# An attention and mixture-of-experts kernel: the expert loop of TensorE's program rolled into a loop over slots

## The chip, the cores and the metric

The kernel runs on one core of one Trainium2 chip. The metric is the time of one execution on the device in microseconds. A core has five engines, each with its own sequencer that takes instructions in program order: PE (TensorE, matrix multiplication; PEld is its weight load), DVE (VectorE), ACT (ScalarE), POOL (GpSimd) and SP (SyncE, which here only starts DMAs). Engines wait for each other through semaphores. A small q behind an engine's name means its sequencer.

## The reference

Two layers, each cross-attention followed by a mixture-of-experts block, over x of 2 x 1024 rows of 256 numbers. The attention reads a context of 154 rows. Each of the four parts is added to x:

```python
x = x + _L0_xattn_ref(_layernorm(x, axis=-1), ctx_1024, ctx_1024, mask_BxSxS2_ik0, L0_xattn_wq, ...)
x = x + _L0_ffn_ref(_layernorm(x, axis=-1), L0_ffn_gate_w, L0_ffn_wg, L0_ffn_wu, L0_ffn_wd)
x = x + _L1_xattn_ref(_layernorm(x, axis=-1), ctx_1024, ctx_1024, fside_BxSxS2_0, ...)
x = x + _L1_ffn_ref(_layernorm(x, axis=-1), L1_ffn_Wg, L1_ffn_W1, L1_ffn_W2)
```

The diff touches the two expert parts. Layer 0 has 8 experts with a hidden width of 1024, layer 1 has 8 with 512. Each row goes to its two best experts; an expert computes act(x Wg) * (x Wu), then multiplies by Wd, and the result is added to the row with the gate's weight. The number of rows of an expert is known only when the kernel runs.

## The kernel before, in words

The rows of x are normalised, routed, and scattered into a DRAM buffer `rows`, where each expert has a region. The host is not in the loop: DVE counts the rows of each expert and writes a small table of integers to SBUF, `table[0]` for layer 0 and `table[1]` for layer 1. A block is 256 rows of one expert; the last block of an expert may be half filled, 128 rows. The table holds each expert's first and last block, and at `TB_PACKED + e` a single number that packs three: the first block, the end, and whether the last block is half filled.

The function `experts(l)` in TensorE's program (from line 882) runs a layer's experts. Blocks are numbered through all experts. `turn_block(g)` waits for the rows of block g, loaded by a DMA that ACT issues, and transposes them with 8 matmuls (L899). `one_block(g, wh, wl, width)` multiplies by the gate and up columns in pairs of 128 columns (4 pairs in layer 0, 2 in layer 1; L651), transposes the next block, then multiplies the hidden values by the down weights. All weights and rows are held as a high and a low fp16 part, so each product is three matmuls. ACT applies the activation, DVE multiplies and splits the hidden values (L1742, L1747), ACT scales the result (L1239), POOL adds it to the rows in DRAM by an indirect DMA. DVE also copies the turned block (L1718) that PE's next block waits for at L909.

Before the first block, PE reads all 8 packed numbers of the layer into registers (L936). The loop over the experts, `for e in range(E)`, is a Python loop, so each of the 8 experts of both layers has its own code. In it a hardware loop `Fori(first, end)` (L942) runs over the expert's blocks; two hardware conditions (L944, L946) choose between a body for the half width (128 rows) and one for the full width. So an expert has two bodies: 128 + 152 matmuls in layer 0 and 68 + 80 in layer 1, each with its weight load. At an expert's start PE waits on `w_ready0` or `w_ready1`, which says that the expert's weights are in SBUF in both parts.

The weights of an expert lie in one of `l.slots` places: 2 in layer 0, 4 in layer 1. SP loads them in pieces of 128 x 1024, ACT makes the high part (L1089) and DVE the low part (L1732) beside the blocks of an expert before. The programs of DVE, ACT, POOL and SP already have hardware loops over the experts. `wait_counted` (L318) waits on a semaphore against a number that is held in a register, and then increments a semaphore that nothing reads.

In the rows of the profile, an ISA row of the program's order shows as FUSED_REGOPS (register arithmetic) or SEQ_ASSERT (the range check of a read number), TENSOR_LOAD is the read of the table, and ALU_OP and COMPARE_BRANCH are the counting and the branches of the loops.

Of the kernel before, what the change touches and what calls it, by code (L numbers as in the profile page):

```python
# [22 lines left out]
P = 128  # L23
# [5 lines left out]
E = 8  # L29
# [12 lines left out]
BLK = 256  # L42
# [4 lines left out]
TB_PACKED = 64  # L47
PACK = 32
# [24 lines left out]
def two_layers(nc, a, out):  # L73
    with ExitStack() as ctx:
# [5 lines left out]
        def S(name):  # L80
            if name not in sems:
                sems[name] = ctx.enter_context(nc.semaphore(name))
            return sems[name]
# [234 lines left out]
        def wait_counted(eng, sem, value):  # L318

            eng.wait_ge(sem, value)  # L320
            eng.sem_inc(S("counted"), 1)
# [327 lines left out]
        def _(pe):  # L649
            def mm(o, l, r, start, stop, **kw):  # L650
                return pe.matmul(o, l, r, start=start, stop=stop, **kw)  # L651
# [238 lines left out]
            def experts(l):  # L890


                r, tb, pairs = l.r, table[l.n], l.pairs

                def turn_block(g):
                    pe.wait_ge(S(r + "_xraw"), g * 16 + 16)
                    for hf in range(2):
                        for part in range(4):
                            last = pe.transpose(psh[:, 6, part * BLK + hf * P:part * BLK + (hf + 1) * P],  # L899
                                                x_raw[:, hf, part * P:(part + 1) * P], identh[:, :])  # L900
                    last.then_inc(S(r + "_xbT_ps"), 1)

                def one_block(g, wh, wl, width):


                    pe.wait_ge(S(r + "_xbT"), g + 1)
                    for j in range(pairs):

                        pe.wait_ge(S(r + "_h32"), g * pairs + j + 1)  # L909
                        for which, col in enumerate((l.gate_col, l.up_col)):  # L910
                            for i in range(2):
                                o = ps[:, 2 * (j % 2) + which, i * BLK:i * BLK + width]
                                for kc in range(KC):
                                    at = col(kc, 2 * j + i)
                                    mm(o, wh[:, at:at + P], xbT[:, 0, kc, 0:width], kc == 0, False)
                                    mm(o, wh[:, at:at + P], xbT[:, 1, kc, 0:width], False, False)
                                    last = mm(o, wl[:, at:at + P], xbT[:, 0, kc, 0:width], False, kc == 1)
                            last.then_inc(S(r + "_gu_ps"), 1)
                    turn_block(g + 1)
                    pe.wait_ge(S(r + "_y"), g + 1)  # L920
                    for c in range(l.hc):
                        if c % 2 == 0:
                            pe.wait_ge(S(r + "_h"), g * pairs + c // 2 + 3)
                        at = l.down_at + c * D
                        for hf in range(width // P):
                            o, tk = ps[:, 4 + hf, 0:D], slice(hf * P, (hf + 1) * P)
                            mm(o, h_hi[:, c, tk], wh[:, at:at + D], c == 0, False)
                            mm(o, h_hi[:, c, tk], wl[:, at:at + D], False, False)
                            last = mm(o, h_lo[:, c, tk], wh[:, at:at + D], False, c == l.hc - 1)
                    last.then_inc(S(r + "_down"), 1)  # L930


                pe.sem_inc(S(r + "_xbT_ps"), 1)
                pe.sem_inc(S(r + "_down"), 1)
                pe.wait_ge(S(r + "_table"), 1)
                packed = [pe.value_load(tb[0:1, TB_PACKED + e:TB_PACKED + e + 1], min_val=0, max_val=PACK * 2 * PACK) for e in range(E)]  # L936
                turn_block(0)
                for e in range(E):
                    first, end, half = packed[e] // (2 * PACK), packed[e] // 2 % PACK, packed[e] % 2
                    pe.wait_ge(S(f"w_ready{l.n}"), (e + 1) * len(l.chunks))  # L940
                    wh, wl = l.w(e % l.slots)[:, 0, :], l.w(e % l.slots)[:, 1, :]
                    with pe.Fori(first, end) as g:  # L942

                        with pe.If(g + half >= end):  # L944
                            one_block(g, wh, wl, P)
                        with pe.If(g + half < end):  # L946
                            one_block(g, wh, wl, BLK)

            def fold_keys():

# [18 lines left out]

            fold_keys()  # L970
            experts(L[0])

            def project_weighed_values():
# [89 lines left out]
            route_positions(L[1], 3)  # L1063
            route_counts(L[1])
            experts(L[1])


# [858 lines left out]
```

## Time and profile before

| | us |
|---|---|
| median of 3 runs | 933.9 |
| lowest and highest | 932.14, 935.36 |
| the profiled execution | 932.14 |
| its span in the trace | 930.4 |
| PE busy (share of the span) | 703.6 (76%) |
| DVE busy | 560.9 (60%) |
| ACT busy | 399.3 (43%) |
| POOL busy | 312.3 (34%) |

The stages in the order of the trace: layer 0's attention and routing up to about 283 us, layer 0's experts to 607, layer 1's attention and routing to 734, layer 1's experts to 914, and the last results until 930.4. The tables of waits say for whom an engine stood idle; "issue" there is idle time in which the engine waited for nothing that the profile shows. The sequencer's own instructions, such as reads of the table and branches, do not count as busy time, but their durations and starts are recorded. The clock column gives the granted share of TensorE's clock: 1.00 is 2.4 GHz and 0.50 is 1.2 GHz.

### The profile page before, as it was taken

The numbers are of one execution on the slowest core, as the hardware profiler recorded it, in microseconds if no ns is written. First come the engines' busy times: TensorE is split into PE (matmuls) and PEld (weight loads), VectorE is DVE, ScalarE is ACT, GpSimd is POOL, SyncE is SP. The second block draws the span as 40 slices with busy tenths as digits, with TensorE's granted clock in tenths as the row PEclk, the third lists the DMA queues.
The fourth block names the chain that finished last, engine by engine and source line by source line (L and its number), as shares of the span: only waits on it lengthen the run. The fifth ranks groups of instructions, "written<-read, shape, count | busy, mean of one in ns | idle before, by whom it ended". The sixth has DMA issues, their size and how long they took to land. (4 is left out here: it accounts for less than half of the span.)

```text
span 930.4 us, 19131 instructions
## 1 busy us (share of the span) xinstructions
PE 703.6 (76%) x6266; PEld 554.1 (60%) x6278; DVE 560.9 (60%) x1403; ACT 399.3 (43%) x716; POOL 312.3 (34%) x317
## 2 busy tenths in 40 slices
PE   5658787987746999999979999967530378787882
PEld 4323545553645888888868878955310267666772
DVE  7787785877574456475554646447986155546441
ACT  1145565766334345454554444424221235535331
POOL 7415101335375223221320213210477123332442
PEclk8898897978777999999998999978655599999997
DMA  4661305203256425263445334130124544554332
GB/s 134 136 122 38 58 0 141 77 13 122 82 168 205 126 36 147 59 163 106 95 116 158 81 97 102 33 108 24 58 97 155 178 114 120 117 125 105 52 60 38
DMA packets 68419, 92.25 MB, mean 99 GB/s; under 512 B 14442, under 2 KB 54435, under 8 KB 68348
## 3 DMA queue, kind: packets, MB, share of 16 engines
q1 hardware_dynamic: 41788, 63.37, 23.2%
q0 software_dynamic: 14592, 16.24, 10.1%
q10 hardware_dynamic: 11968, 11.72, 4.6%
q8 instruction: 42, 0.69, 0.3%
q14 instruction: 29, 0.24, 0.1%
HBM read 64.21 MB, written 29.87 MB: 101 GB/s over the span
## 5 line engine op out<-in xcount | busy, mean ns | idle before, releaser
L1742 DVE TENSOR_TENSOR keys<-probs,ps 128x512 f32<-128x512 f32 x122 | 83.1, 686 | 196.7 <-PE ps L651 102.1
L651 PE MATMUL ps<-keys,slot 128*128 128x256 f16 (+1 forms) x1440 | 148.8, 265 | 16.5 <-DVE keys L1718 7.6
L651 PE MATMUL ps<-keys,probs 128*128 128x256 f16 (+1 forms) x1488 | 140.6, 256 | 15.7 <-issue 10.7
L651 PEld LDWEIGHTS ps<-keys,slot 128*128 128x128 f16 x1440 | 128.2, 100 | 36.1 <-issue 17.8
L651 PEld LDWEIGHTS ps<-keys,probs 128*128 128x128 f16 x1488 | 124.3, 99 | 30.8 <-issue 15.8
L573 POOL DMA_INDIRECT attended<-keys,row_to x42 | 69.1, 1644 | 160.8 <-ACT keys L1239 140.1
L1227 ACT ACTIVATE probs<-ps 128x512 f32<-128x512 f32 x122 | 71.9, 598 | 73.3 <-PE ps L651 69.2
L1239 ACT ACTIVATE keys<-ps,carried 128x256 f32<-128x256 f32 x80 | 33.6, 471 | 161.3 <-issue 77.8
L1231 ACT CAST probs<-keys 128x512 f16<-128x512 f32 x122 | 74.9, 614 | 26.8 <-DVE keys L1742 26.0
L1747 DVE TENSOR_TENSOR probs<-keys,probs 128x512 f16<-128x512 f32 x122 | 83.8, 687 | 3.0 <-ACT probs L1231 1.1
L1661 DVE TENSOR_TENSOR probs<-expo,probs 128x512 f16<-128x512 f32 x80 | 61.9, 784 | 32.6 <-ACT probs L1149 32.3
L651 PE MATMUL ps<-slot,probs 128*128 128x256 f16 x636 | 73.9, 273 | 10.0 <-DVE probs L1747 10.0
L573 POOL DMA_INDIRECT out_x<-keys,row_to x38 | 58.9, 1549 | 63.5 <-ACT keys L1239 57.7
L651 PE MATMUL ps<-probs 128*128 128x256 f16 x612 | 71.1, 273 | 8.3 <-DVE probs L1747 8.3
L651 PEld LDWEIGHTS ps<-slot,probs 128*128 128x128 f16 x636 | 60.1, 98 | 20.4 <-DVE probs L1747 13.8
L1146 ACT ACTIVATE expo<-ps 128x512 f32<-128x512 f32 x80 | 48.1, 602 | 50.6 <-PE ps L651 44.1
L651 PEld LDWEIGHTS ps<-probs 128*128 128x128 f16 x612 | 57.7, 98 | 18.3 <-DVE probs L1747 11.8
L569 POOL COPY row_to<-carried 128x2 int32 x40 | 12.6, 315 | 152.8 <-issue 53.2
L899 PE MATMUL ps<-identh,probs 128*128 128x128 f16 x336 | 26.6, 224 | 41.6 <-DMA probs<-rows 41.5
L1732 DVE TENSOR_TENSOR probs<-inbox,probs 128x1024 f16<-128x1024 f32 x36 | 43.3, 1221 | 13.4 <-ACT probs L1089 13.4
L1732 DVE TENSOR_TENSOR slot<-inbox,slot 128x1024 f16<-128x1024 f32 x33 | 40.1, 1236 | 15.2 <-ACT slot L1089 15.2
L1149 ACT CAST probs<-expo 128x512 f16<-128x512 f32 x80 | 49.0, 618 | 0.0
(266 smaller groups left out, 1152.1 us busy)
## 6 DMA issues: line engine op xcount, KB each, us to landing
inbox<-in_W SPq DMA_DIRECT2D x24, 512.0 KB, 5.3
probs<-rows ACTq DMA_DIRECT2D x44, 260.0 KB, 2.9
inbox<-in_wg SPq DMA_DIRECT2D x16, 512.0 KB, 4.7
inbox<-in_wu SPq DMA_DIRECT2D x16, 512.0 KB, 5.0
inbox<-in_wd SPq DMA_DIRECT2D x16, 512.0 KB, 4.3
rows<-zeros SPq DMA_DIRECT2D x16, 260.0 KB, 3.1
x<-in_x SPq DMA_DIRECT2D x4, 512.0 KB, 7.2
q_out<-queries SPq DMA_DIRECT2D x8, 256.0 KB, 2.1
```

The lines of the kernel that those rows point to most:

```text
L573: pool.indirect_dma_start(out=l.sums, out_offset=bass.IndirectOffsetOnAxis(ap=row_to[:, hf:hf + 1], axis=0), in_=yb[:, hf, :], in_offset=N ...
L651: return pe.matmul(o, l, r, start=start, stop=stop, **kw)
L899: last = pe.transpose(psh[:, 6, part * BLK + hf * P:part * BLK + (hf + 1) * P], x_raw[:, hf, part * P:(part + 1) * P], identh[:, :])
L1146: act.activation(e_ring[:, u % 4, :], ps[:, 4 + u % 2, :], ACT.Exp, scale=float(DK) ** -0.5).then_inc(S("a0_exp"), 1)
L1149: act.copy(p_hi[:, u - 1, :], e_ring[:, (u - 1) % 4, :]).then_inc(S("a0_phi"), 1)
L1227: act.activation(s_act[:, j % 2, :], ps[:, 2 * (j % 2), :], l.act).then_inc(S(r + "_s"), 1)
L1231: act.copy(h_hi[:, 2 * j - 2:2 * j, :].rearrange("p c t -> p (c t)"), h32[:, (j - 1) % 2, :]).then_inc(S(r + "_hh"), 1)
L1239: ins = act.activation(yb[:, hf, :], ps[:, 4 + hf, 0:D], ACT.Identity, scale=carried[:, bass.ds(g, 1), hf, 0:1].rearrange("p b d -> p (b d)"))
L1661: dve.tensor_tensor(p_lo[:, u, :], e_ring[:, u % 4, :], p_hi[:, u, :], ALU.subtract).then_inc(S("a0_plo"), 1)
L1732: dve.tensor_tensor(w[:, 1, at:at + CH], stage[:, n % STAGES, :], w[:, 0, at:at + CH], ALU.subtract).then_inc(S(f"w_ready{l.n}"), 1)
L1742: dve.tensor_tensor(h32[:, j % 2, :], s_act[:, j % 2, :], ps[:, 2 * (j % 2) + 1, :], ALU.mult).then_inc(S(r + "_h32"), 1)
L1747: dve.tensor_tensor(h_lo[:, 2 * j - 2:2 * j, :].rearrange("p c t -> p (c t)"), h32[:, (j - 1) % 2, :], h_hi[:, 2 * j - 2:2 * j, :].rearran ...
```

## The change

Only TensorE's `experts(l)` is changed. The loop over the 8 experts becomes a hardware loop over `E // l.slots` turns, with the slots of a turn written out: 4 turns of 2 experts in layer 0, 2 turns of 4 experts in layer 1. The slot of the weights is so still fixed in the code. The packed number is no longer read for all experts ahead of the first block but for each expert at its start, with an index from the loop's register. The wait for the weights is now against a number worked out from that register, through `wait_counted`. The bodies of a block are the same.

```diff
--- before.py
+++ after.py
@@ -933,18 +933,19 @@
                 pe.sem_inc(S(r + "_xbT_ps"), 1)
                 pe.sem_inc(S(r + "_down"), 1)
                 pe.wait_ge(S(r + "_table"), 1)
-                packed = [pe.value_load(tb[0:1, TB_PACKED + e:TB_PACKED + e + 1], min_val=0, max_val=PACK * 2 * PACK) for e in range(E)]
                 turn_block(0)
-                for e in range(E):
-                    first, end, half = packed[e] // (2 * PACK), packed[e] // 2 % PACK, packed[e] % 2
-                    pe.wait_ge(S(f"w_ready{l.n}"), (e + 1) * len(l.chunks))
-                    wh, wl = l.w(e % l.slots)[:, 0, :], l.w(e % l.slots)[:, 1, :]
-                    with pe.Fori(first, end) as g:
-
-                        with pe.If(g + half >= end):
-                            one_block(g, wh, wl, P)
-                        with pe.If(g + half < end):
-                            one_block(g, wh, wl, BLK)
+                with pe.Fori(0, E // l.slots) as pr:
+                    for slot in range(l.slots):
+                        packed = pe.value_load(tb[0:1, bass.ds(pr * l.slots + slot + TB_PACKED, 1)], min_val=0, max_val=PACK * 2 * PACK)
+                        first, end, half = packed // (2 * PACK), packed // 2 % PACK, packed % 2
+                        wait_counted(pe, S(f"w_ready{l.n}"), (pr * l.slots + slot + 1) * len(l.chunks))
+                        wh, wl = l.w(slot)[:, 0, :], l.w(slot)[:, 1, :]
+                        with pe.Fori(first, end) as g:
+
+                            with pe.If(g + half >= end):
+                                one_block(g, wh, wl, P)
+                            with pe.If(g + half < end):
+                                one_block(g, wh, wl, BLK)
 
             def fold_keys():
 
```

All fences of order below are of PE. First, the head of layer 0's experts. In the kernel before (the last two of the eight reads, the 8 transposes, and the start of the first expert's loop):

```order
L936 TENSOR_LOAD table
L936 ISA x2
L936 TENSOR_LOAD table
L936 ISA x2
L899 MATMUL ps<-identh,probs 128x128 [waits r0_xraw]
L899 MATMUL ps<-identh,probs 128x128 x7
L942 ISA [waits w_ready0]
L942 UNCONDITIONAL_BRANCH
L942 ISA
L944 COMPARE_AND_BRANCH
L906 REGISTER_ALU
```

In the changed kernel:

```order
L899 MATMUL ps<-identh,probs 128x128 [waits r0_xraw,r0_table]
L899 MATMUL ps<-identh,probs 128x128 x7
L937 UNCONDITIONAL_BRANCH
L937 ISA
L939 TENSOR_LOAD table
L939 ISA x2
L320 ISA
L943 ISA [waits w_ready0]
L943 UNCONDITIONAL_BRANCH
L943 ISA
L945 COMPARE_AND_BRANCH
L906 REGISTER_ALU
```

The reads stood ahead of the transposes; now one read stands behind them, ahead of the wait for the weights.

Second, the step from the first expert to the second in layer 0. Before (from the last 11 matmuls of the full-width body):

```order
L651 MATMUL ps<-slot,probs 128x256 x11
L946 UNCONDITIONAL_BRANCH
L942 REGISTER_ALU
L942 COMPARE_AND_BRANCH
L942 ISA [waits w_ready0]
L942 UNCONDITIONAL_BRANCH
L942 ISA
L944 COMPARE_AND_BRANCH
L906 REGISTER_ALU
L909 ISA [waits r0_xbT]
```

In the changed kernel:

```order
L943 REGISTER_ALU
L943 COMPARE_AND_BRANCH
L939 ISA
L939 TENSOR_LOAD table
L939 ISA x2
L320 ISA
L943 ISA [waits w_ready0]
L943 UNCONDITIONAL_BRANCH
L943 ISA
L945 COMPARE_AND_BRANCH
L906 REGISTER_ALU
L909 ISA [waits r0_xbT]
```

The index, the read, the two register instructions behind it and the number for the wait came in between the end of the block loop and the wait for the weights. The counting semaphore's increment is not shown by this listing.

Third, the end of the second expert's code in layer 0. Before, the code of the third expert follows:

```order
L651 MATMUL ps<-probs 128x256 x11
L946 UNCONDITIONAL_BRANCH
L942 REGISTER_ALU
L942 COMPARE_AND_BRANCH
L942 ISA [waits w_ready0]
L942 UNCONDITIONAL_BRANCH
L942 ISA
L944 COMPARE_AND_BRANCH
L906 REGISTER_ALU
```

In the changed kernel the outer loop closes there, and behind it stand the matmuls of layer 1's attention:

```order
L651 MATMUL ps<-probs 128x256 x11
L947 UNCONDITIONAL_BRANCH
L943 REGISTER_ALU
L943 COMPARE_AND_BRANCH
L937 REGISTER_ALU
L937 COMPARE_AND_BRANCH
L651 MATMUL ps<-qs,heads 128x256 [waits folded,ld_v1]
L651 MATMUL ps<-qs,heads 128x256
```

The whole program of PE has 5,032 matmuls before and 2,760 in the changed kernel; the other engines' programs are the same.

## Rows read from the trace of the kernel before

**Rows 1.** windows by stage: bounds, length, busy us (count) per engine, clock, DMA share, GB/s

```profile
283.00:607.00 324.00, 303.21 (x3057) 268.47 (x3058) 178.93 (x297) 154.21 (x253) 82.06 (x68) 0.97 0.42 107
...
734.00:914.00 180.00, 145.74 (x1456) 122.60 (x1456) 90.57 (x174) 77.02 (x131) 61.69 (x54) 0.98 0.43 95
```

**Rows 2.** waits of PE, layer 0's experts: total us, times, longest

```profile
PE ps L651 <- issue: 13.2, 8, 6.5
PE ps L899 <- DMA probs<-rows: 10.3, 1, 10.3
...
PE ps L651 <- DVE keys L1718: 0.9, 1, 0.9
```

**Rows 3.** waits of PE, layer 1's experts

```profile
PE ps L899 <- DMA probs<-rows: 31.2, 4, 29.9
PE ps L651 <- DVE probs L1747: 18.3, 24, 1.1
PE ps L651 <- DVE keys L1718: 9.7, 7, 1.5
PE ps L651 <- issue: 4.1, 5, 0.9
```

**Rows 4.** timeline of PE, layer 0's experts: start, length, instructions, idle before

```profile
347.53 10.65 PE L651 MATMUL ps<-keys,probs 128*128 128x256 f16 x96 [0.87 <-issue]
...
390.33 2.35 PE L651 MATMUL ps<-keys,slot 128*128 128x256 f16 x20 [0.87 <-issue]
392.98 8.47 PE L651 MATMUL ps<-keys,slot 128*128 128x256 f16 x76 [0.29 <-issue]
...
490.06 12.95 PE L651 MATMUL ps<-keys,probs 128*128 128x256 f16 x96 [6.51 <-issue]
...
535.19 0.61 PE L651 MATMUL ps<-keys,slot 128*128 128x256 f16 x4 [0.87 <-issue]
537.82 11.88 PE L651 MATMUL ps<-keys,slot 128*128 128x256 f16 x92 [2.02 <-issue]
```

**Rows 5.** timeline of PE, layer 1's expert 3 begins

```profile
805.22 5.41 PE L651 MATMUL ps<-keys,probs 128*128 128x256 f16 x48 [1.47 <-DVE keys L1718]
```

**Rows 6.** PE's sequencer, L936, L942: count, ns min/median/max, first and last start

```profile
L936 PEldq TENSOR_LOAD <-table x16: 295/314/701, 273.0 to 715.2; - x16
L936 PEldq FUSED_REGOPS  x16: 146/146/165, 273.6 to 715.6; - x16
L936 PEldq SEQ_ASSERT  x16: 18/18/28, 273.8 to 715.8; - x16
...
L942 PEldq FUSED_REGOPS  x56: 105/224/232, 285.4 to 906.4; - x56
...
L942 PEldq COMPARE_BRANCH  x40: 67/209/235, 302.9 to 913.4; - x40
```

**Rows 7.** PE's sequencer at a block's start, L906 and L909

```profile
L906 PEldq ALU_OP  x40: 36/36/45, 286.4 to 906.9; - x40
...
L909 PEldq FUSED_REGOPS  x40: 37/37/42, 287.2 to 907.0; - x40
```

**Rows 8.** DMA queues: span, 283:607, 734:914, then all queues of 405:424.

```profile
q8 instruction: 42, 0.69, 0.3%
...
q8 instruction: 18, 0.29, 0.4%
...
q8 instruction: 10, 0.16, 0.3%
...
q1 hardware_dynamic: 570, 2.07, 33.8%
q0 software_dynamic: 288, 0.26, 12.2%
q10 hardware_dynamic: 344, 0.34, 7.8%
```

**Rows 9.** windows, as rows 1: the clock after the 2.02 us idle

```profile
539.16:542.57 3.41, 3.41 (x19) 2.43 (x17) 0.69 (x1) 0.34 (x1) 1.77 (x2) 0.50 0.28 28
```

## The prediction

> **What bounds the kernel now.** I read the table by stage first. The two expert loops are 504 of the 930.4 us of the span, and PE is busy for 303.2 of 324 us in layer 0's and 145.7 of 180 us in layer 1's, at almost the full clock [rows 1]. So in layer 0 every microsecond in which PE stands still is a microsecond of the kernel. In layer 1 PE is idle a fifth of the time, but the table of PE's waits shows whom for: DVE, which itself waits for PE's last results [rows 3]; a delay of PE goes around that ring and isn't absorbed. Between the loops and after them stands other work, which the diff leaves alone.
>
> Then the waits of PE within layer 0: 13.2 us in 8 idles are put down to "issue", which is time in which PE waits for nothing but its own sequencer [rows 2]. The timeline shows the places. Where expert 1, 2, 4, 6 and 7 begins after a half-filled block, PE is idle for 0.87 to 0.89 us; 6.51 us are at the start of expert 5; 0.29 and 2.02 us lie inside the first block of expert 2 and of expert 6 [rows 4]. Expert 3 starts without an idle. Layer 1 has five more such idles, 4.1 us together [rows 3]. The sequencer walks the branches and register work between two experts while PE empties its queue, and where the last block is short, the queue is empty 0.87 us too soon. Whatever the change adds to that walk is then added to PE's idle in full.
>
> **What is added at an expert's start.** Each expert now has its own read of the table, where before the layer's 8 reads stood in a row ahead of the first block. A read of PE takes 314 ns, the register operation behind it 146, the range check 18; the last three start at 715.2, 715.6 and 715.8, so the group fills 0.62 us with its gaps [rows 6]. Behind it come a register instruction for the table's index, one for the counted wait, and a semaphore increment. A register instruction of PE takes 37 to 232 ns [rows 6, 7], with a gap behind it. PE's index and counted wait have no row of before; the least they can cost is nothing (if they overlap), the most two of the long 232 ns with gaps, 0.6 us. I take 0.4, near the 105 to 146 ns forms. **1.05 us per expert**, bounds 0.65 and 1.6 (with a read of 701 ns, the longest, now and then).
>
> What was removed costs nothing now: the 8 reads lay ahead of the first block, where PE waits for the first rows by DMA (10.3 us in layer 0, 29.9 in layer 1 [rows 2, 3]); that cover stays and nothing is won.
>
> **What of it is exposed**, expert by expert, layer 0 first:
> - First expert: PE waits for DVE's copy of the turned block, L1718 [rows 2]. The sequencer comes to it at 286.4 and goes on at 287.2 [rows 7], so some 0.7 are free: 0.35 exposed. Behind this wait stands only PE itself.
> - Experts 1 and 7: idle 0.87 to 0.89 already, so 1.05 each, 2.1.
> - Experts 2, 4, 6: 1.05, and the outer loop closes, a register operation and a branch of 209 ns [rows 6], 0.3 with gaps; from the second turn on the code was walked before, which may take 0.1 off a branch. 1.25 each, 3.75.
> - Expert 3 follows a full block, with no idle before. Between 0 and 1.05; I take 0.5.
> - Expert 5: PE waits 6.51 us for the weights' low parts (w_ready0). The read stands ahead of that wait: 0. Those weights are split beside expert 4's block, so their arrival moves with expert 4's start and swallows no earlier delay.
> Together 6.7 us.
> - Layer 1: 0.35 for the first; 1.05 each for experts 1, 2, 6 and 7; 1.25 for expert 4, where the outer loop closes. Experts 3 and 5 follow full blocks, and there PE is idle 1.47 us for DVE's copy [rows 5], which hides the walk: 0. Together 5.8 us.
>
> **What the loop gives back.** The rows of the instruction queue show 42 packets of 16 KB, and the count fits each piece of PE's code coming in once: 18 in layer 0's experts, 10 in layer 1's [rows 8]. So an expert is about 2.3 packets of code in layer 0 and 1.3 in layer 1. In the unrolled code a new piece must come in for nearly every expert, and the jump over the half-width body lands just at a piece's end: after 20 matmuls of expert 2 (0.29 us idle) and after 4 of expert 6 (2.02 us idle). In the second of these the clock falls behind the idle: from 539.16 for 3.41 us it was 0.50, 1.2 of 2.4 GHz [rows 9], and the 92 matmuls took 11.88 us where 96 at the full clock take 10.65 [rows 4], 1.7 us lost. If the loop's code stays in, both stalls go: 0.29 + 2.02 + 1.7 = **4.0 us back**. The instruction queue then shows some 24 packets. What is late next at expert 6 is the ordinary start idle.
>
> **The clock.** The new idles are about 0.87 + 1.05 = 1.9 us at six starts (the idles of layer 1 are 4.1 / 5 = 0.82 us now) and 2.1 to 2.2 at the four where an outer loop closes. The one idle of 2.02 us beside the 0.87 ahead of it cost a clock fall; 1.47 us idles in layer 1 did not. So new falls, each 1.7 us, are to be expected at some of them, none at others; I take one.
>
> **Sum.** 6.7 + 5.8 - 4.0 + 1.7 = +10.2 us. The profiled run took 932.1 us (span 930.4), the fastest of the three runs shown; their median is 933.9. 932.1 + 10.2 is 942.3, and 944.1 against the median; I say 943.0.
>
> **A rule that speaks against the change.** The part of before that bears on keeping code is 405 to 424 us: there PE jumps back from the end of expert 2's full-width body to the loop's head, runs the body again, and the queue table has only the three data queues, none of instructions [rows 8]. So at least the three pieces that the expert spans were kept. The Trainium skill, in "Runtime: NRT & Kernel Launch", section "Instruction fetch mechanics", says that a taken branch outside the current window of two pages forces a fetch before execution goes on, and that kernels prefer full unrolling for that. The trace disagrees with two pages for PE's loop of 2.3; it doesn't show a loop of 4.6 (two experts of layer 0) or 5.1 pieces (four of layer 1). If the page's window held, each of the four jumps back would stall, and the sum would be that of rival 2 instead of +10.2.
>
> **Rivals.**
> 1. More clock falls. The idles of 1.9 to 2.2 us cost a fall at five or more of the ten starts instead of one: 4 x 1.7 more, 949 us, up to 957. For it: the 2.02 us idle. Against: it had 0.87 us just ahead.
> 2. The loop's code is not kept. Each of four jumps back meets a missing piece, and the jump over the half-width body often a second. A miss cost 2.02 us of idle behind 4 matmuls, so about 2.8 without them, and 1.7 of clock: 4 x 4.5 = 18 us more, and up to 29. 958 to 970 us. For it: 4.6 and 5.1 pieces are more than was seen kept. Against: three pieces kept, and one more fetched ahead.
> 3. No change. In layer 1 PE's delay is swallowed: ACT and the scatter-adds of POOL set the pace there, and the starts only eat PE's idle fifth. Then 5.8 us fall away, and with no clock fall the sum is 6.7 - 4.0 = +2.7, 935 us. Against: in layer 1 PE waits for DVE and, once the first rows are in, 1.3 us for DMA [rows 3], nowhere for POOL.
> 4. Faster. The start idle is not the sequencer's walk but the wait for a result that PE itself calls for, and the read hides under it as it does at expert 5. Then only what comes back counts, -4.0 us: 928 to 930. It decides from the point where less than 0.3 us of the 1.05 is exposed at the ten starts. Against it: "issue" in the table of waits, and five idles alike within 0.02 us, which waits for data rarely are.
>
> **How the numbers follow.** My case (0 to 3 falls, 0.9 to 1.3 us per start: 939 to 948) 0.60; rival 1 0.12; rival 2 0.07; rival 3 0.12; rival 4 0.09. The range 934 to 952 leaves out rival 4, rival 2 and the end of rival 1. A change under 0.3% (2.8 us) can't be told from none: faster 0.08, same 0.12, slower 0.80. The own range of my case is 939 to 948.
>
> **What would show it.** In the profile of the changed kernel: PE idle 1.8 to 2.2 us by "issue" at the starts of experts 1, 2, 4, 6 and 7 of both layers; 16 reads of the table in PE's sequencer, spread over the loops; no idle inside the first blocks of experts 2 and 6 of layer 0; 24 or 25 instruction packets on that queue, none of them at a jump back. I am wrong if these starts show idles under 1.2 us, if packets come again at each turn, if the first blocks behind a start run at the lower clock in most places, or if layer 1's stage isn't longer by 4 to 8 us.

## The result, and the profile after

| | before | changed |
|---|---|---|
| median of 4 runs each, us | 933.14 (932.14 to 935.36) | 945.55 (942.73 to 950.69) |
| ratio over all recorded executions, with its 95% interval | 1 | 1.0155 [1.0109, 1.0202] |
| profiled execution, us (span) | 932.1 (930.4) | 953.17 (951.5) |
| first transpose of layer 0's experts starts at | 285.38 | 291.93 |

The medians of these four runs lie 12.4 us apart, where 9.1 were predicted (943.0 against the median of 933.9). The ratio rests on more executions, 21 of the changed kernel between 941.3 and 955.2 us with a median of 949.6; 1.55% of 933.1 us are 14.5 us. The profiled execution of the changed kernel is a long one: its first transpose of the experts already comes 6.5 us late, in front of which the change touches nothing. So its stages are compared, not its span.

The windows from the first transpose of a layer's experts to the end of the matmuls that follow, of the kernel before (bounds, length, busy us (count) of PE, PEld, DVE, ACT, POOL, clock, DMA share, GB/s; they are a little longer than those of [rows 1], since they run to the last matmul):

```profile
285.38:611.70 326.32, 307.91 (x3088) 271.93 (x3088) 179.09 (x298) 155.90 (x256) 81.17 (x67) 0.98 0.41 106
734.62:913.80 179.18, 145.71 (x1456) 122.60 (x1456) 90.48 (x173) 77.02 (x131) 61.69 (x54) 0.98 0.43 94
```

The same windows of the changed kernel:

```profile
291.93:625.80 333.87, 309.98 (x3088) 272.56 (x3088) 178.89 (x298) 156.00 (x257) 81.14 (x67) 0.97 0.39 102
749.55:934.90 185.35, 144.97 (x1456) 122.74 (x1456) 90.53 (x173) 76.74 (x131) 61.75 (x54) 0.98 0.42 94
```

Layer 0's experts take 7.55 us more: PE is busy 2.07 us longer for the same 3,088 matmuls, at a mean clock of 0.97 instead of 0.98, and idle 5.48 us longer. Layer 1's take 6.17 us more, with PE busy 0.74 us less and idle 6.91 longer. The two stages make 13.7 us. The idles are where they were expected. Waits of PE of the changed kernel in layer 0's experts (total us, times, longest), where [rows 2] has 13.2 by issue and 0.9 by L1718:

```profile
PE ps L651 <- issue: 17.1, 7, 6.5
PE ps L899 <- DMA probs<-rows: 9.6, 1, 9.6
...
PE ps L651 <- DVE keys L1719: 1.7, 1, 1.7
PE ps L651 <- DVE probs L1748: 0.5, 3, 0.2
```

And in layer 1's, where [rows 3] has 4.1 by issue:

```profile
PE ps L651 <- DVE probs L1748: 18.4, 23, 1.1
PE ps L651 <- DVE keys L1719: 10.2, 7, 1.5
PE ps L651 <- issue: 9.8, 5, 2.3
```

The waits for DVE in layer 1, 28.0 us before and 28.6 now, did not shrink: nothing swallowed the 5.7 us. The timeline of PE shows the starts one by one (start, length, instructions, idle before); first layer 0, experts 0 to 7:

```profile
294.66 12.52 PE L651 MATMUL ps<-keys,slot 128*128 128x256 f16 x96 [1.72 <-DVE keys L1719]
...
356.86 10.65 PE L651 MATMUL ps<-keys,probs 128*128 128x256 f16 x96 [1.91 <-issue]
...
401.38 10.65 PE L651 MATMUL ps<-keys,slot 128*128 128x256 f16 x96 [2.21 <-issue]
...
434.98 10.65 PE L651 MATMUL ps<-keys,probs 128*128 128x256 f16 x96 [0.24 <-issue]
...
479.53 12.25 PE L651 MATMUL ps<-keys,slot 128*128 128x256 f16 x96 [2.21 <-issue]
...
504.00 11.97 PE L651 MATMUL ps<-keys,probs 128*128 128x256 f16 x96 [6.53 <-issue]
...
549.80 12.32 PE L651 MATMUL ps<-keys,slot 128*128 128x256 f16 x96 [2.21 <-issue]
...
595.65 10.65 PE L651 MATMUL ps<-keys,probs 128*128 128x256 f16 x96 [1.82 <-issue]
```

Then layer 1, experts 1, 2, 4, 6 and 7:

```profile
782.55 5.41 PE L651 MATMUL ps<-keys,slot 128*128 128x256 f16 x48 [1.82 <-issue]
...
811.36 5.41 PE L651 MATMUL ps<-keys,probs 128*128 128x256 f16 x48 [1.95 <-issue]
...
852.40 5.41 PE L651 MATMUL ps<-keys,slot 128*128 128x256 f16 x48 [2.35 <-issue]
...
892.87 5.41 PE L651 MATMUL ps<-keys,probs 128*128 128x256 f16 x48 [1.82 <-issue]
...
919.49 5.41 PE L651 MATMUL ps<-keys,probs 128*128 128x256 f16 x48 [1.82 <-issue]
```

Against [rows 4] an idle of 0.87 has become 1.82 to 1.91, and 2.21 where the outer loop closes. The first blocks of experts 2 and 6 run as one piece of 96 matmuls, so both stalls are gone. A length of 12.3 instead of 10.65 marks a first block behind whose idle the clock fell. The windows on three such places and on one without (columns as above):

```profile
479.43:482.84 3.41, 3.31 (x16) 2.40 (x17) 0.00 (x0) 2.23 (x4) 1.73 (x2) 0.50 0.28 75
499.91:506.74 6.83, 2.75 (x13) 1.94 (x14) 2.39 (x2) 1.35 (x2) 3.51 (x2) 0.50 0.71 195
551.10:554.50 3.40, 3.40 (x18) 2.42 (x17) 0.57 (x1) 0.60 (x1) 3.10 (x2) 0.50 0.27 28
401.40:412.00 10.60, 10.60 (x99) 9.50 (x100) 5.54 (x7) 7.53 (x12) 3.29 (x3) 1.00 0.33 80
```

The granted clock was 0.50, 1.2 of 2.4 GHz, at experts 4, 5 and 6, and full at expert 2, behind the same idle of 2.21 us. The fall at expert 5, where PE waits for the weights, was there before.

PE's sequencer in the changed kernel (count, ns min/median/max, first and last start), against [rows 6]:

```profile
L939 PEldq FUSED_REGOPS  x26: 51/162/165, 292.7 to 917.8; - x26
L939 PEldq TENSOR_LOAD <-table x16: 299/306/502, 292.2 to 917.5; - x16
L939 PEldq SEQ_ASSERT  x16: 18/22/28, 293.0 to 918.0; - x16
L320 PEldq FUSED_REGOPS  x16: 37/37/42, 293.0 to 918.1; - x16
L321 PEldq EVENT_SEMAPHORE  x16: 51/51/51, 293.1 to 918.2; - x16
L937 PEldq COMPARE_BRANCH  x6: 82/214/214, 399.0 to 934.6; - x6
```

Read, index and range check are spread over the loops, 16 times; L320 and L321 are the number and the increment of `wait_counted`, L937 the branch of the outer loop. At expert 1 of layer 0 the walk from the branch behind the last body to the first matmul (354.1 to 356.86) takes 2.8 us; it took 1.7 in the kernel before (345.8 to 347.53). The instruction queue, over the whole span:

```profile
q8 instruction: 24, 0.39, 0.2%
```

It was 42 before [rows 8]. From 370 to 600 us, where layer 0's loop jumps back three times, the table of queues of the changed kernel has no row of q8:

```profile
q1 hardware_dynamic: 4911, 17.85, 23.0%
q0 software_dynamic: 4159, 3.10, 11.7%
q10 hardware_dynamic: 4080, 3.99, 6.7%
q14 instruction: 2, 0.02, 0.0%
```

The two packets of q14 are of a second instruction queue, with 29 packets over the span in both kernels and 2 in this stretch in both; the diff doesn't move it. On q8 the kernel before fetched 14 packets in this stretch. From 849 to 935 us, over layer 1's jump back, there is none on q8 either.

### The profile page after: what moved, and what is told of

It reads as the page before. It is cut to its first block and busy times, and to the rows that moved or that the text cites. A ratio compares the mean times of both kernels' runs of the same rounds, so it can differ in the third digit from the quotient of the medians.

```text
span 951.5 us, 19208 instructions
## 1 busy us (share of the span) xinstructions
PE 711.4 (75%) x6278; PEld 556.7 (59%) x6279; DVE 560.2 (59%) x1403; ACT 398.9 (42%) x716; POOL 313.0 (33%) x317
## 5 line engine op out<-in xcount | busy, mean ns | idle before, releaser
L1748 DVE TENSOR_TENSOR probs<-keys,probs 128x512 f16<-128x512 f32 x122 | 83.8, 686 | 2.8 <-ACT probs L1232 0.9
L1733 DVE TENSOR_TENSOR probs<-inbox,probs 128x1024 f16<-128x1024 f32 x36 | 43.3, 1221 | 13.2 <-ACT probs L1090 13.2
L651 PE MATMUL ps<-penalties,identb 128*128 128x462 bf16 x96 | 34.9, 363 | 18.2 <-DVE mx L1525 7.3
```

The costliest lines, as they stand in the source:

```text
L1733: dve.tensor_tensor(w[:, 1, at:at + CH], stage[:, n % STAGES, :], w[:, 0, at:at + CH], ALU.subtract).then_inc(S(f"w_ready{l.n}"), 1)
L1748: dve.tensor_tensor(h_lo[:, 2 * j - 2:2 * j, :].rearrange("p c t -> p (c t)"), h32[:, (j - 1) % 2, :], h_hi[:, 2 * j - 2:2 * j, :].rearran ...
```

## The experiments

The theory: the walk of PE's sequencer at an expert's start, longer by the read and its register work, adds itself to PE's idle in full, and each of the two layers pays for itself. Its rivals: the new order of code or its fetches make the difference; one layer swallows its share; the hardware loop itself is what costs. All ratios are against the kernel before on the same chip, with a 95% interval.

**How far one profile can be trusted.** The kernel before, unchanged, and the changed kernel once more.

> The kernel before, unchanged, against itself: how far its time and its stages move from run to run. The profile of the changed kernel was already 6.5 us late when the first expert of layer 0 began (291.9 against 285.4 us), in code that the change leaves alone. My theory: that is scatter of the attention stage and no cost of the change, so ratio 1.000 within 0.003, single runs over a range of 5 us or more, and a first expert start that can lie anywhere from 283 to 293 us. The rival: the change itself makes the attention later, since its program lies elsewhere; then this kernel starts its experts at 285 to 286 us again.

> The changed kernel once more, five rounds. Theory: the two expert stages are 13.5 us longer than before in sum (7.4 in layer 0, 6.1 in layer 1), the rest is scatter: ratio 1.011 to 1.016. The starts of experts show PE idles of 1.8 to 2.35 us again. If the attention is made later by the change, the ratio is 1.018 or more and the first expert of layer 0 starts at 290 us or later again.

The kernel before against itself gave 1.0000 [0.9979, 1.0022], with single executions from 928.2 to 937.1 us. The changed kernel gave 1.0152 [1.0126, 1.0177], 948.18 against 933.99, +14.2 us. Its profiled execution was the shortest of six, 941.27. The idles at the starts were those of the first profile within 0.02 us (the first expert's 1.79 instead of 1.72); the stages took 331.0 and 185.0 us, and the first transpose came at 286.5. So layer 1 pays 5.8 to 6.2 us, and layer 0 4.7 to 7.5, by how often the clock falls among other things. Whole microseconds beside that are scatter of the attention ahead of the experts: the first transpose came at 285.4 and 286.2 us in the kernel before and at 291.9 and 286.5 in the changed one, and at 288.9 in the kernel below whose layer 0 is the old text.

**One layer at a time.** The changed loop in one layer, the old text in the other:

```diff
-                packed = [pe.value_load(tb[0:1, TB_PACKED + e:TB_PACKED + e + 1], min_val=0, max_val=PACK * 2 * PACK) for e in range(E)]
-                turn_block(0)
-                for e in range(E):
...
+                if l.n == 0:
+                    turn_block(0)
+                    with pe.Fori(0, E // l.slots) as pr:
...
+                else:
+                    packed = [pe.value_load(tb[0:1, TB_PACKED + e:TB_PACKED + e + 1], min_val=0, max_val=PACK * 2 * PACK) for e in range(E)]
...
```

(for layer 1 the condition is `l.n == 1`)

> Only layer 0's experts use the rolled loop, layer 1's are unrolled as before. Theory: read and wait at the starts cost 8 us in layer 0, the two stalls inside first blocks (0.29 and 2.02 us) go, one or two clock falls come or stay: +4.5 to +7.5 us, and layer 1's expert stage stays 179 to 181 us long. Rival (clock and phase of the whole program, not the starts): anything between 0 and +12 with layer 1's stage longer too.

> Only layer 1's experts use the rolled loop. Theory: PE's delay at five starts goes around the ring with DVE: +5 to +7 us, with the stage at 185 to 186 us in place of 179, and layer 0 with its 2.02 us stall at expert 6 as before. Rival (layer 1 swallows PE's delay, ACT and POOL set its pace): 0 to +2 us.

Layer 0 alone: 1.0084 [1.0046, 1.0122], +7.9 us. Layer 1 alone: 1.0066 [1.0043, 1.0089], +6.2 us. Together 14.1, and the whole change cost 14.2: each layer pays for itself. (The two intervals are 7 and 4 us wide, so the closeness of the sums is in part luck; the stages say the same.) Layer 1's stage grew from 179.2 to 185.4, and layer 0's stayed at 326.5, with both stalls still in it. That settles rival 3 of the prediction: layer 1 swallows nothing.

Layer 0 alone showed something new. Timeline and sequencer of that kernel:

```profile
295.58 13.35 PE L651 MATMUL ps<-keys,slot 128*128 128x256 f16 x96 [7.07 <-issue]
```

```profile
L946 PEldq COMPARE_BRANCH  x21: 81/220/5692, 289.5 to 610.8; - x21
```

The first branch over the half-width body took 5.69 us instead of 0.49, and PE stood idle 7.07 us at the first expert instead of 1.7. One instruction packet came in between 287.5 and 295.5. The stage took 338.4 us.

**Does it matter where the code lies?** Four reads more ahead of layer 0's first block, unused, in the kernel before; they move all code behind them by 12 instructions and lie in a time in which PE waits for the first rows.

```diff
+                for e in range(4 if l.n == 0 else 0):
+                    pe.value_load(tb[0:1, TB_PACKED + e:TB_PACKED + e + 1], min_val=0, max_val=PACK * 2 * PACK)
                 turn_block(0)
```

> The kernel before with four reads of the table more ahead of layer 0's first block, where PE waits for rows by DMA anyway; their values are not used. They cost nothing there and move the code behind them by 12 instructions. Theory (a piece of code is fetched only when the one ahead of it is entered, so a jump that lands just ahead of a piece's end must wait): the 2.02 us stall behind 4 matmuls of expert 6 is gone, and the stall of expert 2 comes earlier and longer, behind 13 to 15 matmuls instead of 19 or 20, 0.8 to 1.2 us instead of 0.3 to 0.6. Layer 0's stage is 1 to 3 us shorter than its 326.4, the total 0.996 to 1.000. Rival (the stalls belong to those experts' data or weights, not to where the code lies): both stalls stay behind 20 and 4 matmuls.

Missed: 1.0070 [1.0035, 1.0105]. The stalls moved, but did not go. Timeline of that kernel, experts 2 and 6 of layer 0:

```profile
393.50 1.70 PE L651 MATMUL ps<-keys,slot 128*128 128x256 f16 x14 [0.87 <-issue]
396.45 9.12 PE L651 MATMUL ps<-keys,slot 128*128 128x256 f16 x82 [1.25 <-issue]
...
542.47 12.32 PE L651 MATMUL ps<-keys,slot 128*128 128x256 f16 x96 [3.90 <-issue]
...
565.10 13.42 PE L651 MATMUL ps<-keys,slot 128*128 128x256 f16 x96 [4.62 <-issue]
```

At expert 2 the first piece is 14 matmuls instead of 20: the stall sits at a place in the code, and moved with it. At expert 6 the jump over the half-width body now met code that was not there: 3.90 us of idle. The branch took 3.37 us. After the loop's jump back, at the second block, the same branch over the half-width body took 5.44 us and PE stood again, 4.62 us, though the code it jumps to had just run. The queues between 560 and 565.2:

```profile
q8 instruction: 2, 0.03, 4.1%
```

Over the span it fetched 46 packets instead of 42. So after the miss on a jump, pieces that had been there seem to have been fetched again. Twelve instructions of padding cost 7 us, half of what the change costs, and by another mechanism.

**The read without the loop.** Unrolled as before, but each expert's read at its own start.

```diff
-                packed = [pe.value_load(tb[0:1, TB_PACKED + e:TB_PACKED + e + 1], min_val=0, max_val=PACK * 2 * PACK) for e in range(E)]
                 turn_block(0)
                 for e in range(E):
-                    first, end, half = packed[e] // (2 * PACK), packed[e] // 2 % PACK, packed[e] % 2
+                    packed = pe.value_load(tb[0:1, TB_PACKED + e:TB_PACKED + e + 1], min_val=0, max_val=PACK * 2 * PACK)
+                    first, end, half = packed // (2 * PACK), packed // 2 % PACK, packed % 2
```

> The expert loop stays unrolled, but each expert's number is read at its own start, with a constant index and the plain wait. It does the part of the change that reads late, without the loop. Theory (the read with its two instructions behind it is the larger part of the added 1.0 us): PE's idle at the starts of experts 1, 2, 4, 6 and 7 is 1.45 to 1.6 us in place of 0.87, the ten starts cost 6 to 8 us together, ratio 1.006 to 1.009. 42 instruction packets again. Rival (the outer loop's own instructions are the price, the read hides): idles under 1.1 us and ratio under 1.003.

1.0160 [1.0118, 1.0202], +14.6 us, more than expected. The starts after a half-filled block show 1.54 to 1.60 us of idle in layer 0 and 1.41 to 1.62 in layer 1, 0.6 to 0.9 more than before, which is the read. But the code moved too, and the timeline has two stalls of the other kind:

```profile
431.74 13.36 PE L651 MATMUL ps<-keys,probs 128*128 128x256 f16 x96 [3.31 <-issue]
...
546.67 0.72 PE L651 MATMUL ps<-keys,slot 128*128 128x256 f16 x5 [1.58 <-issue]
549.74 11.77 PE L651 MATMUL ps<-keys,slot 128*128 128x256 f16 x91 [2.35 <-issue]
```

Expert 3 had no idle before. So the read costs about as much without the loop, and the unrolled text loses more to missing code than the loop does.

**Twice the suspected cost.** The changed kernel with the read made twice.

```diff
                        packed = pe.value_load(tb[0:1, bass.ds(pr * l.slots + slot + TB_PACKED, 1)], min_val=0, max_val=PACK * 2 * PACK)
+                        pe.value_load(tb[0:1, bass.ds(pr * l.slots + slot + TB_PACKED, 1)], min_val=0, max_val=PACK * 2 * PACK)
```

> The changed kernel with the read at each expert's start done twice. It measures one read's price and the clock's share. Theory: each exposed start grows by 0.7 to 0.85 us to 2.6 to 3.2 us, ten times, and the longer idles now cost clock falls in most of layer 0's five starts (1.7 us each): layer 0's stage 338 to 343 us, layer 1's 189 to 191, ratio to before 1.025 to 1.035. If a second read hid behind the first, ratio 1.016. If the clock didn't depend on these idles, layer 0's stage would be 335 to 337.

1.0326 [1.0278, 1.0373], 965.81 against 933.87 us. The idles grew to 2.48 to 2.94, by 0.65 to 0.68 us at each start of layer 0 and 0.57 to 0.83 in layer 1, against the second profile of the changed kernel: one read with its index and check, in full on PE's idle. In layer 1 the clock now fell at each of the five starts; the timeline:

```profile
787.59 7.08 PE L651 MATMUL ps<-keys,slot 128*128 128x256 f16 x48 [2.63 <-issue]
...
818.86 7.08 PE L651 MATMUL ps<-keys,probs 128*128 128x256 f16 x48 [2.74 <-issue]
```

48 matmuls took 7.08 us, 5.41 in the changed kernel behind its 1.82 to 2.35. Layer 1's stage took 198.7 us instead of 185.0: the longer idles are 3.8 us of that, the clock 8.0 (four first blocks of 7.08 and one of 6.74 instead of 5.41); the other 1.9 are at the first expert, whose idle was 2.06 instead of 1.40 and whose first 48 matmuls took 8.24 instead of 7.01. The first branch of layer 0 took 4.74 us in this execution.

**The long first branch.** The same 12 instructions ahead of the first block, in the kernel with only layer 0 rolled and in the whole changed kernel.

> The kernel with only layer 0 rolled, and four unused reads of the table ahead of its first block, where PE waits for rows by DMA. In the profile without them, the first expert's branch took 5.69 us, and an instruction packet came only at its end. Theory (the border of two pieces of code lay among the transposes that wait for the rows, so the next piece was asked for only after the wait): 12 instructions more put the border ahead of the wait, the branch takes under 0.5 us, layer 0's stage is 330 to 334 us in place of 338.4, ratio 1.003 to 1.008. Rival (that branch waited for busy DMA queues by chance): the same kernel can show either, and the ratio stays at 1.008.

> The whole changed kernel, with four unused reads of the table more ahead of layer 0's first block, under the wait for rows. Two of the four profiles whose code has the changed kernel's place there show a first branch of over 5 us, two don't; with 12 instructions more, the run with layer 0 rolled had none. Theory (that stall is in part of the changed kernel's executions and makes its times scatter from 941 to 955 us): no long branch, layer 0's stage 330 to 334 us, ratio 1.009 to 1.013 in place of 1.015. Rival (the stall was chance or worth little): ratio 1.014 or more again.

```diff
                pe.wait_ge(S(r + "_table"), 1)
+                for e in range(4 if l.n == 0 else 0):
+                    pe.value_load(tb[0:1, TB_PACKED + e:TB_PACKED + e + 1], min_val=0, max_val=PACK * 2 * PACK)
                turn_block(0)
```

Layer 0 alone went from 1.0084 to 1.0044 [1.0015, 1.0074], the whole change from 1.0152 to 1.0102 [1.0062, 1.0142]. The intervals overlap in both pairs, so neither pair shows the gain by itself. The two profiles have no long branch, which is weak evidence, since two of four without the padding have none either; that of the whole kernel:

```profile
L947 PEldq COMPARE_BRANCH  x40: 81/220/498, 290.5 to 916.9; - x40
```

Without the padding two of four profiled executions of that layout had it (layer 0 alone, and the doubled read; the two of the changed kernel did not). So the place of the code alone, on which the expectation with layer 0 rolled rests, doesn't decide it. What tells them from the others stands in the table of queues. The instruction queue from 260 to 290 us, while PE waits for its first rows, has in the changed kernel

```profile
q8 instruction: 1, 0.02, 0.2%
```

and in those two no such row. All other profiled executions have a packet there, at 274 to 282 us. So the code of the first expert had not been asked for ahead when the branch came. Why it isn't in some executions of the same code, these runs don't tell.

**Without the added walk, and without the jumps.** First the kernel before, with the full-width body written ahead of the half-width one. It has 24 more increments of an unused semaphore ahead of layer 0's first block, which only move code.

```diff
-                        with pe.If(g + half >= end):
-                            one_block(g, wh, wl, P)
                        with pe.If(g + half < end):
                            one_block(g, wh, wl, BLK)
+                        with pe.If(g + half >= end):
+                            one_block(g, wh, wl, P)
```

> The kernel before, unrolled, with the full-width body ahead of the half-width one in the code, so that the usual first block of an expert needs no jump over 266 instructions; 24 increments of the unused counting semaphore ahead of layer 0's first block (about 2 us, under the wait for rows) keep the jump behind the full body away from a border. Theory (a jump to a piece that wasn't asked for yet makes the stalls, and a taken branch costs 140 to 260 ns more than one not taken): no idle inside the first blocks of experts 2 and 6, starts idle 0.6 to 0.75 us in place of 0.87, layer 0's stage 320 to 324 us (326.4 before), layer 1's 177.5 to 179 (179.2), ratio 0.990 to 0.997. Rival (stalls come with new code however it is reached): both stalls stay, ratio 0.998 to 1.001.

0.9939 [0.9909, 0.9969], 927.51 us: faster than before. The starts' idles fell from 0.87 to 0.19 to 0.23, more than expected. Timeline of that kernel, experts 1 and 2 of layer 0:

```profile
348.83 10.65 PE L651 MATMUL ps<-keys,probs 128*128 128x256 f16 x96 [0.19 <-issue]
390.94 5.41 PE L651 MATMUL ps<-keys,slot 128*128 128x256 f16 x48 [0.19 <-issue]
...
410.56 10.65 PE L651 MATMUL ps<-keys,slot 128*128 128x256 f16 x96 [2.19 <-issue]
```

A start after a half-width block used to jump over one body at the end of the expert and over another at the beginning of the next; now it does neither, and 0.68 us are gone. The sequencer's rows at expert 1 hold most of it: branches of 217, 344 and 77 ns became one of 75 ns, the rest is gaps. A stall of missing code stands at expert 2's second block instead of in its first; the branch ahead of it took 3.25 us.

Then the changed kernel with the next expert's number read inside the block, behind the transposes, and kept in a register; and the same with the full-width body first. Both also have three unused reads ahead of layer 0's first block, which with the new instructions there move its code by 12. So the fair partner of the first is the changed kernel moved by 12 (1.0102), not the plain one.

```diff
                    turn_block(g + 1)
+                    ahead()
...
+                coming = pe.alloc_register(f"coming{l.n}")
+                pe.reg_mov(coming, pe.value_load(tb[0:1, TB_PACKED:TB_PACKED + 1], min_val=0, max_val=PACK * 2 * PACK))
...
-                        packed = pe.value_load(tb[0:1, bass.ds(pr * l.slots + slot + TB_PACKED, 1)], min_val=0, max_val=PACK * 2 * PACK)
+                        packed = pe.snap(coming, min_val=0, max_val=PACK * 2 * PACK)
+
+                        def ahead():
+                            pe.reg_mov(coming, pe.value_load(tb[0:1, bass.ds((pr * l.slots + slot + 1) % E + TB_PACKED, 1)], min_val=0, max_val=PACK * 2 * PACK))
```

> The changed kernel with each expert's number read one expert early: every block, behind its transposes, reads the next expert's number and keeps it in a register, where PE's queue is full. Three unused reads ahead of layer 0's first block move the code by 12 instructions with the new ones, as in the run with layer 0 rolled. Theory (the read in the walk from one expert to the next is the price of the change): starts idle 0.95 to 1.25 us in place of 1.82 to 2.2, no clock falls behind them, layer 0's stage 322 to 327 us, layer 1's 179.5 to 182, ratio 0.997 to 1.003. Rival (the price is the loop and the counted wait): starts over 1.5 us and ratio over 1.007.

> The read ahead of the run before and the full-width body first, with the rolled loops. Theory: both savings add, starts idle 0.75 to 1.1 us, 25 or 26 instruction packets, layer 0's stage 320 to 325 us, layer 1's 178.5 to 181, ratio 0.992 to 0.999. Rival: the order of the bodies gives nothing once the loop's code stays in, then the times equal the run with the read ahead alone.

Read ahead: 1.0005 [0.9974, 1.0035], 935.12 us, the time of the kernel before, in a hardware loop and with 24 packets. Its interval lies clear of that of the changed kernel moved by 12, [1.0062, 1.0142], so the gain isn't the padding's. The starts show 1.06 to 1.19 us, and 1.44 where the outer loop closes. So of some 1.0 us that a start paid, 0.73 to 0.77 in layer 0 and 0.68 to 0.90 in layer 1 were the read with its index; the rest, 0.2 to 0.4 where no outer loop closes, I put down to the register copy, the counted wait and the semaphore increment, which no run takes apart. With the full-width body first as well: 0.9942 [0.9914, 0.9969], 928.52 us, starts of 0.43 to 0.88, also with 24 packets. The rolled kernel then beats the kernel before by as much as the unrolled one with its bodies exchanged (0.9939).

The stages of the profiled executions, in us, with the places in the two expert stages where the granted clock was 0.50:

| kernel | layer 0's experts | layer 1's experts | falls, layer 0 + layer 1 |
|---|---|---|---|
| before | 326.3 | 179.2 | 2 + 0 |
| before, again | 326.6 | 178.7 | 1 + 0 |
| changed | 333.9 | 185.3 | 3 + 0 |
| changed, again | 331.0 | 185.0 | 2 + 0 |
| layer 0 only | 338.4 | 179.6 | 3 + 0 |
| layer 1 only | 326.5 | 185.4 | 2 + 0 |
| before, moved by 12 | 336.0 | 179.3 | 3 + 0 |
| late read, unrolled | 336.4 | 183.6 | 3 + 0 |
| read twice | 342.6 | 198.7 | 3 + 5 |
| layer 0 only, moved by 12 | 332.4 | 179.6 | 3 + 0 |
| changed, moved by 12 | 333.1 | 184.9 | 3 + 0 |
| full body first | 322.9 | 177.8 | 1 + 0 |
| read ahead | 325.8 | 182.1 | 1 + 0 |
| read ahead, full body first | 321.7 | 177.8 | 1 + 0 |

(one fall of each layer 0 is that of expert 5's wait; falls within a stage's first 8 us are not counted)

## Why the prediction was right, and where it was not

The sign, the mechanism and the range held; the forecast of +9.1 us on the median stands against 12.4 measured, and 14.2 in the second comparison. Step by step:

- **The sum by layer**: 4.4 us for layer 0 (6.7 - 4.0 + 1.7), measured 4.7 and 7.5; 5.8 for layer 1, measured 5.8 and 6.2. The sum of 10.2 was then put at 943.0, between two bases (the profiled execution and the median), which is 9.1 above the median: 1.1 of the shortfall is that choice.
- **The price of a start**, 1.05 us: measured 0.93 to 1.04 at experts 1 and 7 of layer 0 (0.95 to 1.15 in layer 1). The doubled read (0.65 more) and the read ahead (0.73 to 0.77 less) show that it is the read for most of it.
- **Where the outer loop closes**, 1.25 us: mis-sized. It was 1.34 (0.87 to 2.21) at experts 2, 4 and 6, and in layer 1 0.95 to 2.35, 1.40. The branch at L937 took up to 214 ns, and the register work with it 36 and 68. The 0.1 us taken off a branch for code walked before was there: the branch at a start (L945) took 342 ns at expert 1 and 220 at experts 2, 4, 6 and 7, where the kernel before took 341 or 344 each time (L944). Closing the outer loop so cost about 0.4 us instead of 0.3.
- **First expert**, 0.35: mis-sized. Its idle went from 0.86 to 1.72, in layer 1 from 0.86 to 1.39. The first read took 502 ns and the first branch 489, both longer than the later ones, and in some executions that branch takes 5 us more, which no term held.
- **Expert 3**, 0.5: 0.24. **Expert 5**, 0: right, 6.51 became 6.53.
- **Layer 1**, +5.8: close, 5.8 to 6.2 (the first expert and expert 4 cost more than was said). Experts 3 and 5 kept their 1.47 us wait for DVE.
- **Not in the sum**: three short waits of 0.17 to 0.20 us for DVE (L1748), ahead of the last matmuls of half-width blocks, 0.5 together.
- **Given back**, 4.0: the two stalls went, 2.3 us, as said. The 1.7 for expert 6's clock did not come back in the profiled execution: the fall appeared again behind the new idle of 2.21 us. In the second profile expert 6 had no fall, but neither had the second profile of the kernel before, so the 1.7 was a matter of the single execution and no fixed gain. This is the step that failed, and it follows from the prediction's own lines: an idle of 2.02 us was expected to be replaced by one of 2.1 to 2.2 and to take its fall along.
- **The clock**, one new fall: mis-sized. Beside the fall of expert 5, which all kernels have, the changed loop in layer 0 had one (expert 1) or two (4 and 6, 1 and 4, or 2 and 4), and the kernel before one or none. In the second profile of the changed kernel the sum of give-back and new fall came out as predicted, in the first it was 1.6 us more.

That the loop's code stays in was right; rival 2 is refuted by 24 packets, none of them at a jump back. The Trainium skill, in "Runtime: NRT & Kernel Launch", section "Instruction fetch mechanics", has a branch outside a window of two pages force a fetch; PE's loop of 4.6 packets of 16 KB ran over its jumps back without one, so for this loop the measurement decides against that window. Its other half, that execution waits for such a fetch, agrees with the branches of 3.2 to 5.7 us seen here. Rival 1, five falls or more, came only with the doubled read. Rival 3 fell with layer 1 rolled alone, rival 4 with the late and the doubled read.

Left open: why the first expert's code isn't fetched ahead in some executions of the same code; how many packets PE keeps, and why the padded kernel lost pieces it had; and how the 12.4 to 14.5 us divide, since the stages of two profiles explain 10.5 and 13.7. The long first branch, in executions that have it, may be part of the rest; no run shows how often it comes.

## What to carry to other kernels

Work added where an engine's sequencer walks between two loops is paid in full when the last body before it is short and its queue is empty: count the rows by "issue" at that place first, and read what the next turn needs inside the body, where matmuls cover it. In a loop with two bodies, write first the one that the next turn starts with: two jumps over long bodies cost about 0.7 us at a start of layer 0 here, against the 0.93 to 1.34 that the change added. And when code is moved, look for instruction packets and stalls that move with it; padding of 12 instructions made the same kernel 0.7% slower.

## What the runs showed of the hardware that was not expected

- A branch of PE took 77 to 81 ns or 209 to 220 ns in most cases, 0.34 to 0.50 us mostly the first time on new code, and 3.2, 3.4, 3.7, 4.7, 5.4 and 5.7 us at the stalls of missing code.
- After such a miss, PE stood again behind the jump back into code that had just run (4.62 us, two packets came in), while a loop of 4.6 packets runs without any fetch when nothing misses.
- An idle of 2.21 us before the same kind of block was followed by a granted clock of 0.50 at experts 4 and 6 and by the full clock at expert 2, in one execution; in another, expert 1 with 1.92 us had the fall and those three had none. Behind the starts of 1.41 to 1.62 us of the late read there was none; behind those of 2.48 to 2.94 us of the doubled read there were seven in ten.
